# Six layers of local attention and feed-forward as one pipeline over tiles

### Which function is being tuned?

```python
def attn_layer(x, Wqkv, qs, ksc, Wo):
    qkv = x @ Wqkv
    q, k, v = jnp.split(qkv, 3, -1)
    ...
    q = l2norm(q) * qs
    k = l2norm(k) * ksc
    ...
    q = q * cos * scale + rotate_half(q) * sin * scale
    k = k * cos * inv + rotate_half(k) * sin * inv
    out = local_attention(q, k, v)
    ...
    return out @ Wo

def ffn_layer(x, g, bln, W1, b1, W2, b2):
    mu = x.mean(-1, keepdims=True)
    var = ((x - mu) ** 2).mean(-1, keepdims=True)
    xn = (x - mu) / jnp.sqrt(var + 1e-05) * g + bln
    hg = xn @ W1 + b1
    a, gate = jnp.split(hg, 2, -1)
    return a * jax.nn.gelu(gate, approximate=False) @ W2 + b2
for i in range(DEPTH):
    x = attn_layer(shift_tokens(x), Wqkv[i], q_scale[i], k_scale[i], Wo[i]) + x
    x = ffn_layer(shift_tokens(x), ln_g[i], ln_b[i], W1[i], b1[i], W2[i], b2[i]) + x
```

### Which lines change?

The two blocks per layer become one block for all six layers. Its loop body is 16 slots written out, from tile 4 of one layer to tile 3 of the next, so that the next layer's first tiles are projected while the last tiles of this one are attended to. Each chunk of the feed-forward is spread over the four slots that follow its last tile: transposes forth and normalisation, gate products and Gelu, up products, down product. All transposes, feed-forward products and the output product take turns on the two banks of `psC`.

Per tile, VectorE's clamp of the squared norms goes to GpSimd, the copy of the key halo goes to ScalarE, and the shift and split of the inputs are done per 512 tokens by ScalarE and VectorE. The subtraction of the maximum writes into `prob` directly, and the exponential works in place. VectorE sums the squares of the keys behind the division of the values; before, it did so ahead of it. The feed-forward's normalisation goes from VectorE to ScalarE. The low halves of the weights are made on VectorE instead of GpSimd, the rotary table of a layer is made on GpSimd in eight parts during the layer before, and the squares lie in the tile of `x`, which is loaded again at the end. `xa` and `xb` have a zero column ahead of each sequence.

```diff
-        with nc.Fori(0, LAYERS) as layer:
-            attention.emit(nc, m, d, k, layer)
-            ffn.emit(nc, m, d, k, layer)
...
+class Turns:
+    ATTENTION = "p0 p1 k0 k1 q0 q1 o0 o1 w".split()
+    WITH_FFN = ("p0 p1 F k0 k1 q0 q1 o0 o1 w".split(), "p0 p1 B G0 k0 k1 G1 q0 q1 G2 o0 o1 w".split(),
+                "p0 p1 U0 U1 k0 k1 U2 q0 q1 o0 o1 w".split(), "p0 p1 k0 k1 q0 q1 Y o0 o1 w".split())
+    BY_DVE = ("w", "U0", "U1", "U2", "Y")
...
+            def beside(region, layer, n, place):
+                step = n % 4, place
+                if step == (0, "v"):
+                    normed_in(region, layer, n)
+                elif step == (1, "Q"):
+                    normed_back(region, layer, n)
+                elif step == (1, "v"):
+                    gate_up(region, layer, n, 0, 1)
+                elif step == (1, "k"):
+                    gate_up(region, layer, n, 1, 1)
+                elif step == (1, "q"):
+                    gate_up(region, layer, n, 2, 1)
+                elif step == (2, "p"):
+                    gate_up(region, layer, n, 0, 0)
+                elif step == (2, "Q"):
+                    gate_up(region, layer, n, 1, 0)
+                elif step == (2, "k"):
+                    gate_up(region, layer, n, 2, 0)
+                elif step == (3, "q"):
+                    down(region, layer, n)
+            def slot(region, layer, n, project_next=True, scores_next=True, ffn=True):
+                if project_next:
+                    project(layer, n + 2, "v")
+                    project(layer, n + 2, "k")
+                pe.wait_ge(exp_done, tile(layer, n) + 1)
+                for g in range(2):
+                    transpose4(take(region, layer, n, f"p{g}"),
+                               lambda j: prob[:, 4 * g + j, :, :].rearrange("p e j -> p (e j)"))
+                if ffn:
+                    beside(region, layer, n, "p")
+                if project_next:
+                    project(layer, n + 2, "q")
+                if ffn:
+                    beside(region, layer, n, "Q")
+                values(region, layer, n)
+                if ffn:
+                    beside(region, layer, n, "v")
+                if scores_next:
+                    hats(region, layer, n)
+                if ffn:
+                    beside(region, layer, n, "q")
+                pe.wait_ge(norm_done, tile(layer, n) + 1)
+                for g in range(2):
+                    transpose4(take(region, layer, n, f"o{g}"), lambda j: o[:, 4 * g + j, :, :].rearrange("p e f -> p (e f)"))
+                if scores_next:
+                    scores(region, layer, n)
+                dst = take(region, layer, n, "w")
+                pe.wait_ge(tr_act, turns.number(region, layer, n, "o1", "act"))
+                if n % NT == 0:
+                    pe.wait_ge(wo_in, START + 16 * layer + n // NT * 16 + 16)
+                for hp in range(PAIRS):
+                    mm = nc.tensor.matmul(dst[:, 0:P], wo[:, hp, :], OT[:, hp, :], start=hp == 0, stop=hp == PAIRS - 1)
+                mm.then_inc(tr_ps, 1)
...
+            def norms(layer, n, what):
+                x = "kq".index(what)
+                dve.wait_ge(pchain, START + 3 * (2 * (tile(layer, n) - START) + x - 2) + 3)
+                nc.vector.tensor_reduce(ss[:, x, :], sq[:, x, :].rearrange("p (h f) -> p h f", f=DH), AX.X, ALU.add)\
+                    .then_inc(ss_done, 1)
...
+            def slot(region, layer, n, project_next=True, scores_next=True, ffn=True, attend=True, shifted=True):
+                f = n % 4
+                if ffn and f == 1:
+                    ffn_offsets(layer, n)
+                if attend:
+                    row_sums(layer, n)
+                if project_next:
+                    rotate(layer, n + 2, "k")
+                    if n == 13 and region == "body":
+                        weights_lo(layer + 1, "v")
+                        weights_lo(layer + 1, "k")
+                if ffn and f == 2:
+                    for i in range(2):
+                        gated(region, layer, n, i)
+                if attend:
+                    weighted(region, layer, n)
+                if project_next:
+                    norms(layer, n + 2, "k")
+                if ffn and f == 2:
+                    gated(region, layer, n, 2)
+                if project_next:
+                    rotate(layer, n + 2, "q")
+                    if ffn and f == 3:
+                        ffn_out(region, layer, n)
+                    norms(layer, n + 2, "q")
+                    if n == 13 and region == "body":
+                        weights_lo(layer + 1, "q")
+                elif ffn and f == 3:
+                    ffn_out(region, layer, n)
+                if ffn and f == 0:
+                    ffn_statistics(region, layer, n)
+                if shifted and f == 0:
+                    shifted_lo(layer, n // 4 + 1)
+                if scores_next:
+                    subtract_maximum(region, layer, n + 1)
+                if attend:
+                    residual(region, layer, n)
...
+            def finish(layer, n, what):
+                x, u = "kq".index(what), n % 2
+                count = 2 * (tile(layer, n) - START) + x
+                pool.wait_ge(ss_done, START + count + 1)
+                pool.wait_ge(rot_done, START + count + 1)
+                nc.gpsimd.tensor_tensor(t1[:, x, :], t1[:, x, :], t2[:, x, :], ALU.add).then_inc(pchain, 1)
+                nc.gpsimd.tensor_scalar(ss[:, x, :], ss[:, x, :], 1e-24, None, ALU.max).then_inc(pchain, 1)
+                pool.wait_ge(pchain, START + 3 * count + 2)
+                nc.gpsimd.tensor_tensor(rn[:, x, :], ss[:, x, :], m.minus_half[:, 0:H], ALU.pow).then_inc(pchain, 1)
+                pool.wait_ge(pchain, START + 3 * count + 3)
+                nc.gpsimd.tensor_tensor(hat[:, u, 1 - x, :].rearrange("p (hp e f) -> p e hp f", e=2, f=DH),
+                                        t1[:, x, :].rearrange("p (e hp f) -> p e hp f", e=2, f=DH),
+                                        spread(rn[:, x, :].rearrange("p (e hp) -> p e hp", e=2), 3, DH),
+                                        ALU.mult).then_inc(khat_done, 1)
...
+            with pool.Fori(0, LAYERS - 1) as layer:
+                for n in range(4, 20):
+                    slot("body", layer, n)
+            final = LAYERS - 1
+            for n in range(4, NT + 4):
+                slot("last", final, n, project_next=n + 2 < NT)
```

More of the change, by code:

```diff
@@ L174, in _ @@
         def _(pe):
[L175 removed]
+            pe.wait_ge(const_in, 5 * 16)
             for t in range(NT):
@@ L563, in _, with __init__, number, through @@
             add_out(use(PAIRS, 1), -1)
+class Turns:
[3 more added lines that the diff above has]
+    BY_DVE = ("w", "U0", "U1", "U2", "Y")
+    def __init__(self):
+        first = [(-1, name) for name in ("k0", "k1", "q0", "q1")]
+        first += [(n, name) for n in range(4) for name in self.ATTENTION]
+        body = [(n, name) for n in range(4, 20) for name in self.WITH_FFN[n % 4]]
+        last = [(n, name) for n in range(4, 20) for name in self.WITH_FFN[n % 4]
+                if n < 15 or n == 15 and name[0] not in "kq" or n > 15 and name[0] in "FBGUY"]
+        self.regions = {"first": first, "body": body, "last": last}
+    def number(self, region, layer, n, name, whose):
+        turns = self.regions[region]
+        i = turns.index((n, name))
+        return self.through(region, layer, i, whose)
+    def through(self, region, layer, i, whose):
+        def count(turns):
+            return sum(whose == "all" or (name in self.BY_DVE) == (whose == "dve") for _, name in turns)
+        done = START + count(self.regions[region][:i + 1])
+        if region == "first":
+            return done
+        return layer * count(self.regions["body"]) + count(self.regions["first"]) + done
+    def entering(self, region, layer, whose):
+        return self.through(region, layer, -1, whose)
+    def bank(self, region, n, name):
+        return self.regions[region].index((n, name)) % 2
+    def emptied(self, region, layer, n, name):
+        i = self.regions[region].index((n, name))
+        if i >= 2:
+            who = "dve" if self.regions[region][i - 2][1] in self.BY_DVE else "act"
+            return who, self.through(region, layer, i - 2, who)
+        if region == "first":
+            return None
+        who = ("act", "dve")[i]
+        return who, self.entering(region, layer, who)
@@ L566, in windowed_layers @@
 def windowed_layers(nc, m, d):
+    W = H * DH
+    Q, K = 0, 1
+    T4 = CH // P
+    turns = Turns()
     with ExitStack() as ctx:
         sb, ps, sem = tensors(ctx, nc, "b_")
[L569 to L576, removed]
@@ new lines, in _, with at, fat, tile @@
+                nc.gpsimd.memset(veps[:, :], LN_EPS).then_inc(table_done, S // P)
+        block = ctx.enter_context(nc.Block())
+        ln_g, ln_b, b2 = (cols[:, i:i + 1] for i in range(3))
+        def at(n):
```

(227 more changed lines are left out.)

885 lines of the change are left out of this document (285 added, 600 removed).

### What does the profiler show before the change?

How to read it: one execution, slowest core, us unless ns; L and a number is a source line. 1 busy time by engine, 2 the same in 40 slices (tenths; PEclk the granted TensorE clock), 3 DMA queues, 4 the chain that set the end, 5 groups by cost and what they waited for, 6 DMA issues and landing times. The chain is left out here.

```text
span 3895.4 us, 102400 instructions
## 1 busy us (share of the span) xinstructions
PE 3234.1 (83%) x39684; PEld 2067.7 (53%) x39684; DVE 2851.3 (73%) x4400; ACT 1822.0 (47%) x2727; POOL 2338.4 (60%) x1146
## 2 busy tenths in 40 slices
PE   5898898688778877876887788778865999999989
PEld 2444444366547655763675477467632444444378
DVE  3667667598669857985896689588855777777767
ACT  2555555344334533442443344344422766766633
POOL 3444434388558846872885588478723777777700
PEclk9999999899889988998998899989977999999999
DMA  1000000122212212221221122122200000000000
GB/s 38 7 5 5 7 5 5 41 66 59 61 41 65 61 37 62 65 54 46 60 65 55 45 61 65 38 63 59 54 22 6 3 3 3 3 3 3 3 21 27
DMA packets 86861, 135.13 MB, mean 35 GB/s; under 512 B 19937, under 2 KB 34273, under 8 KB 85729
## 3 DMA queue, kind: packets, MB, share of 16 engines
q1 hardware_dynamic: 86752, 133.50, 12.9%
HBM read 31.71 MB, written 1.05 MB: 8 GB/s over the span
## 5 line engine op out<-in xcount | busy, mean ns | idle before, releaser
L1055 POOL TENSOR_TENSOR bt_rn<-bt_ss,minus_half 128x16 f32<-128x16 f32 x180 | 526.7, 2926 | 230.7 <-DVE bt_ss L965 221.4
L487 POOL TENSOR_TENSOR a_prob<-a_prob,a_scale 128x1024 f32<-128x1024 f32 (+1 forms) x192 | 278.2, 1466 | 408.7 <-DVE a_scale L538 207.4
L1057 POOL TENSOR_TENSOR bt_t<-bt_t 128x1024 f32<-128x1024 f32 x180 | 426.7, 2371 | 0.0
L888 ACT ACTIVATE bt_prob<-bt_sc 128x1024 f32<-128x1024 f32 x96 | 101.5, 1057 | 634.0 <-DVE bt_sc L979 634.0
L700 POOL TENSOR_TENSOR bt_hat<-bt_t,bt_rn 128x1024 f32<-128x1024 f32 x180 | 342.8, 1905 | 27.4 <-POOL bt_t L1057 19.9
L1635 ACT ACTIVATE c_prob<-c_psS 128x2048 f32<-128x2048 f32 x128 | 240.4, 1878 | 215.9 <-DVE c_pairs L1745 134.0
L1675 POOL TENSOR_TENSOR c_acc<-c_acc,c_pairs 128x1024 f32<-128x1024 f32 x96 | 228.2, 2377 | 82.9 <-DVE c_pairs L1745 82.9
L764 PE MATMUL bt_psC<-ident,bt_prob 128*128 128x128 f32 x768 | 129.0, 322 | 177.3 <-ACT bt_prob L888 177.2
L438 ACT ACTIVATE a_prob<-a_psS,a_nmax 128x512 f32<-128x512 f32 (+3 forms) x384 | 219.4, 580 | 119.7 <-DVE a_nmax L512 119.7
L1516 PE MATMUL c_psS<-c_Q,c_K 64*128 64x512 f32 x1032 | 259.3, 621 | 3.4 <-ACT c_prob L1635 3.4
L1527 PE MATMUL c_psO<-c_prob,c_V 128*64 128x512 f32 x1024 | 246.4, 601 | 13.5 <-DVE c_heads L1734 13.5
(11 more groups left out here) (245 smaller groups left out, 8076.5 us busy)
## 6 DMA issues: line engine op xcount, KB each, us to landing
bt_win<-b_v SPq DMA_DIRECT2D x576, 128.0 KB
bt_win<-b_v SPq DMA_DIRECT2D x384, 64.0 KB
b_w_raw<-in_b_wqkv SPq DMA_DIRECT2D x7, 1536.0 KB, 6.5
b_wo<-in_b_wo SPq DMA_DIRECT2D x7, 512.0 KB, 7.2
e_w_gu<-in_e_gate_up SPq DMA_DIRECT2D x18, 128.0 KB, 2.0
b_w<-in_b_w SPq DMA_DIRECT2D x6, 341.0 KB, 3.0
a_wb<-in_a_wqkv SPq DMA_DIRECT2D x9, 192.0 KB, 2.4
a_wa<-in_a_wqkv SPq DMA_DIRECT2D x9, 192.0 KB, 2.4
```

The lines of the kernel that those rows point to most:

```text
L487: nc.gpsimd.tensor_tensor(prob[:, i % 4, :, c * CH:c * CH + n], prob[:, i % 4, :, c * CH:c * CH + n], spread(scale[:, i % 2, c, :], 2, n), ...
L1055: nc.gpsimd.tensor_tensor(rn[:, x, :], ss[:, x, :], m.minus_half[:, 0:H], ALU.pow).then_inc(s.pchain, 1)
L1057: nc.gpsimd.tensor_tensor(t1[:, x, :], t1[:, x, :], t2[:, x, :], ALU.add).then_inc(s.pchain, 1)
```

### What were the times without the change?

| | before |
|---|---|
| median of three runs | 3895.91 us |
| profiled execution | 3897.53 us |
| its span | 3895.4 us |
| PE busy over the span | 3234.1 us (83%) |
| VectorE (DVE) busy | 2851.3 us (73%) |
| GpSimd (POOL) busy | 2338.4 us (60%) |
| ScalarE (ACT) busy | 1822.0 us (47%) |

### Did it help?

Run time went down by 2.5%.

The kernel after the change takes 3800.69 us (median of four runs, 3796.87 to 3806.07), against 3896.93 us before: a ratio of 0.9752 with a 95% interval of 0.9735 to 0.9769. The forecast was 3588 us. It is faster, but by 96 us and not by 308.

What follows compares the result with a forecast made beforehand. TensorE was to bound each tile at 17 us plus waits, 18.2; six layers of 291 us make 1747, with fill 45 and drain 40 1832, 308 less than 2140. Kernel: 3588 us, 3490 to 3690 in 8 of 10 cases.

Steps and rivals of the forecast that it cites:

- The seam goes: Between two layers' steady states: the stretch of 22 + 51 + 39 us, TensorE at 66 to 77%, is removed five times.
- The two ends: Start and end of the six layers: one fill of about 45 us and one drain of about 40.
- 18.2 us per slot, with TensorE as the limit: Each tile of the six layers: TensorE becomes the limit at 17 us plus waits, taken as 18.2 us.
- TensorE's work: Per tile: 14.4 us busy before, plus 2.4 to 2.6 of feed-forward, 17 us in all.
- the term for its waits: Per tile on TensorE: waits on top of its 17 us of work, giving 18.2 us.
- the banks freed by VectorE: U, Y and output banks: VectorE frees them in its order, so waits arise, most in the down product's slot.
- The sums of the key squares, done by VectorE behind the division, let the scores start 1.2 us earlier: VectorE's order in each tile: with these sums behind the division, the scores start some 1.2 us earlier.
- Clamp, halo and shift leave VectorE; GpSimd ends near 16 us per tile: Per tile: VectorE loses 1.8 us, ends near 14.7; GpSimd gains two clamps (0.5 each) and the table, ends near 16.

### Why was the prediction wrong?

The prediction said that the six layers would fall from 2140 to 1832 us, as 96 slots (one for each tile of 128 tokens in each layer) of 18.2 us and 85 us of filling and draining. They took about 2047 us: the seam between the layers went, but the slots grew longer than forecast, above all the one in four that carries the feed-forward's normalisation. Step by step:

- **The seam goes.** Right. It took 102.5 to 103.9 us from the last slot of one layer to the first of the next; now that slot takes 20 to 21 us. (TensorE was busy 65 to 77% of the three stretches of the seam; the prediction read 66 to 77.) The two ends came out some 20 us shorter than forecast: outside the 95 intervals from the first slot's end to the last's (1963.6 us) lie 83 us, where the sum had 85 and one slot of 18.2.
- **18.2 us per slot, with TensorE as the limit.** This is the step that failed. The mean was 20.7 us, and over 95 slots the difference is 235 us; less the 20 us of the ends, that is the whole shortfall. TensorE's work was sized right: it is busy 17.3 us per slot, where 17 were forecast. What failed is the term for its waits, 1.2 us per slot, where it idled 3.8 us (61 us in a layer). Slots in which the feed-forward's transposes forth, its up products or its down product ride along came near it, with 19.0, 19.0 and 18.5 us. The slot with its normalisation took 26.3 us. The prediction summed the work of every engine and named the banks freed by VectorE as the place to wait, most in the slot with the down product, which was the shortest; the trace puts 3.7 us of a layer down to the banks freed behind the up products and the down product, and 22.2 us to the wait for the normalised tokens. The sum had no term for a result that stands behind other work in GpSimd's order.
- **The main cause** of the shortfall is that wait: the power of 128 x 4 elements for the inverse deviation of the feed-forward's normalisation, 1.0 us of GpSimd's work, stood behind some 15 us of its work on keys and queries. With only that instruction put between keys and queries the kernel took 3694.9 instead of 3800.7 us, and the slot 22.2 instead of 26.3. So 106 of the 213 us by which the kernel missed its forecast are shown to be this one place in a queue. The rest is not shown: the slot still takes 4 us more than 18.2, 24 times, and bank turns, Gelu and the order of ScalarE's copies were not tried one by one.
- **The engine through which it costs** is not the one that waits longest for it. VectorE waited 175.6 us for the power, TensorE 138.6 us for the tokens normalised with it. With VectorE's instruction moved behind 3.9 us of other work its wait fell to 41.5 us, but the kernel took 3819.4 us, 19 us more, as VectorE now waited for the value products, 160.6 us instead of 66.0. TensorE's transposes of the normalised tokens stand ahead of the value products in its order; that this order carries the cost fits the waits, and no run changed it.
- **The sums of the key squares, done by VectorE behind the division, let the scores start 1.2 us earlier.** Wrong in sign as the kernel stands. With them ahead of the division again it took 3755.7 us, 45 us less, since GpSimd's work begins with them and the late power ends it. With the power already early the same undoing cost 21 us, 3716.0 against 3694.9: so with the power early there is a gain, but of 0.2 us per slot and not 1.2.
- **Clamp, halo and shift leave VectorE; GpSimd ends near 16 us per tile.** About right: GpSimd is busy 247.1 us per layer, 15.4 per slot (the clamp takes 0.25 us, taken as 0.5), and VectorE 221.3, 13.8 per slot, where 14.7 were expected.
- **What the sum also left out** is the turn of the loop, its jump back to the start of the body of 16 slots. The first slot of a body that follows a turn takes 24.6 to 26.0 us, where slots of its kind take 19.0; in the one read, VectorE stood still 5.2 us and TensorE 3.7 us with no wait that the profile shows but "issue". Four turns are some 25 us. In one layer TensorE idles 15.5 us under "issue", with the turn. This was read from the trace and not tested.

The 18.2 us were a bound by TensorE's work with a small term for waits, and the range was put around it as if the orders of the engines would let it be reached.

### What carries over to other kernels?

When two stages are folded into one software pipeline, write down for every result that passes between engines at which place of the producer's queue it is made and at which place of the consumer's it is needed; here a 1 us instruction behind some 15 us of other work kept its reader waiting 7.3 us each time, and to move it won 106 us over 24 uses. When an idle time is to be removed, move the waiting instruction of one engine first to see whether that engine carries the path: VectorE's longest wait here did not. And when one part of a change moves the work of an engine later, look at what stands last in that engine's order, not only at the work that was moved.

### What did the runs show of the hardware?

Instructions of VectorE with both inputs in SBUF were held up while GpSimd streamed 128 x 1024 elements. With the power between GpSimd's work on keys and queries, the offsets of 128 x 4 took 2.33 us instead of 0.16; with the key sums ahead of the division, the two halves of the split of 64 x 512 took 2.38 and 2.79 us instead of 0.68 and 0.69; each ended within 0.6 us of the end of GpSimd's instruction. In five places of the second of these kernels the first half of the split began within 0.02 us of GpSimd's pass: it took its 0.67 to 0.68 us, and the pass some 0.5 us more than elsewhere. This is what the Trainium skill says in "SBUF — State Buffer", section "Who interferes with whom": a VectorE instruction with two SBUF inputs contends with a GpSimd instruction that reads SBUF. The power on 128 x 16 is such an instruction as well, but did not hold VectorE up: in the kernel after, one ran from 1196.83 to 1199.76 us, and the split that started at 1198.81 took 0.68 us. So it went in all 22 places of that kernel where the first half of the split began under such a power. Here the measurement decides: the long powers of few elements did VectorE no harm, the passes over many did.

That VectorE would stop for 5.2 us and TensorE for 3.7 us after a turn of the loop was not expected either. The Trainium skill, "Runtime: NRT & Kernel Launch", section "Instruction fetch mechanics", says that a taken branch to a place outside the window of fetched pages waits for a fetch. The trace agrees in the place, the first instructions after the branch; what the pause consists of no run here shows.
